# Feed-forward preparations placed inside the attention's last sequence

## The edit

During the last sequence (b = B - 1) VectorE computes the norms of the 28 tiles that are ready, the rows of sequence 0 and both parts of w1; ScalarE makes the rounded copy of w1 and copies sequence 0's transposes, which TensorE makes in slot 9. Between the last sequence and `body(B, ...)` each engine runs a new `next_stage`: VectorE and ScalarE make the parts of sequence 0, ScalarE loads the GELU table, TensorE runs the first layer of sequence 0. Behind the attention only the last four tiles are normed. The parts of w1 and of x get memory that isn't shared with the attention; `wout` and `hidT` move into memory that is, so the load of `wout` is issued after the last `h2_ready`, ahead of the class gather.

```diff
-SHARED = 2 * 2 * NH * T
+SHARED = B * T // 4 + 2 * D + 14 * TC * D
...
-        wout = late_part(NATOM, HT, D)
-        hidT = late_part(HT, 2, NCLS, B)
+        w1_cut = late_part(2, HID)
...
+        wout = sb("wout", [P, NATOM, HT, D])
+        hidT = sb("hidT", [P, HT, 2, NCLS, B])
...  phase_b
             body(B - 1, 1, True, True, False, False)
+            next_stage()
             body(B, 0, False, True, False, False)
...  SyncE
             load(w2[:, :, :], "w2", "ffn_in")
-            load(wout[:, :, :, :], "wout", "wout_in")
...
             sp.wait_ge(s["h2_ready"], B)
+            load(wout[:, :, :, :], "wout", "wout_in")
             h_seq = h[:, :, :].rearrange("p (b c) d -> p b c d", c=TC)
             for n in range(NCLS):
                 sp.dma_start(hcls[n * B:(n + 1) * B, :], h_seq[n:n + 1, :, 0, :])\
...  ScalarE, slot
+                if isinstance(b, int) and b == B - 1 and k == 7:
+                    act.wait_ge(s["w_cuts"], 1)
+                    act.activation(w1_hi[:, :, :], w1_cut, ACT.Copy).then_inc(s["w_highs"], 1)
+                if isinstance(b, int) and b == B - 1 and k == 11:
+                    transposed(0)
...
-            phase_b(act, slot)
-            act.preload_act_table(ACT.Gelu)
-            act.wait_ge(s["w_cuts"], 1)
-            act.activation(w1_hi[:, :, :], w1_cut, ACT.Copy).then_inc(s["w_highs"], 1)
...
-            transposed(0)
-            x_high(0)
+            def next_stage():
+                x_high(0)
+                act.preload_act_table(ACT.Gelu)
+            phase_b(act, slot, next_stage)
...  VectorE, slot
+                if isinstance(b, int) and b == B - 1 and k == 3:
+                    dve.wait_ge(s["h2_ready"], B - 2)
+                    variances(EPS_LN, slice(0, TC * (B - 2)))
+                if isinstance(b, int) and b == B - 1 and k == 5:
+                    roots(slice(0, TC * (B - 2)))
+                    rows_of(0)
+                if isinstance(b, int) and b == B - 1 and k == 6:
+                    dve.wait_ge(s["ffn_in"], 64)
+                    dve.tensor_scalar(w1_cut.bitcast(I32), w1[:, :, :].bitcast(I32), MASK, None,
+                                      ALU.bitwise_and).then_inc(s["w_cuts"], 1)
+                if isinstance(b, int) and b == B - 1 and k == 9:
+                    dve.wait_ge(s["w_cuts"], 1)
+                    dve.tensor_tensor(w1_lo[:, :, :], w1[:, :, :], w1_cut, ALU.subtract)\
+                        .then_inc(s["w_lows"], 1)
                 if k % HG == 0:
                     sums(b, k, now, ahead)
...
-            phase_b(dve, slot, loops)
-            dve.wait_ge(s["h2_ready"], B)
-            variances(EPS_LN)
-            roots()
-            (the two instructions on w1, as above)
-            rows_of(0)
-            x_parts(0)
+            def next_stage():
+                x_parts(0)
+                rows_of(1)
+            phase_b(dve, slot, next_stage, loops)
+            dve.wait_ge(s["h2_ready"], B)
+            last_tiles = slice(TC * (B - 2), TILES)
+            variances(EPS_LN, last_tiles)
+            roots(last_tiles)
             class_rows()
             def step(b, r, more, before):
                 if more:
-                    rows_of(b + 1)
+                    if not isinstance(b, int) or b:
+                        rows_of(b + 1)
                     x_parts(b + 1)
...  TensorE, slot
+                if isinstance(b, int) and b == B - 1 and k == 9:
+                    pe.wait_ge(s["h2_ready"], B - 1)
+                    transposes(0)
...
-            phase_b(pe, slot)
-            pe.wait_ge(s["w_lows"], 1)
-            pe.wait_ge(s["w_highs"], 1)
+            def next_stage():
+                pe.wait_ge(s["w_lows"], 1)
+                pe.wait_ge(s["w_highs"], 1)
+                pe.wait_ge(s["s_min"], B * NH)
+                first(0, 0)
+            phase_b(pe, slot, next_stage)
+            pe.wait_ge(s["h2_ready"], B)
...
-            transposes(0)
             def step(b, r, more, before):
-                first(b, r)
+                if not isinstance(b, int) or b:
+                    first(b, r)
                 if more:
                     transposes(b + 1)
```

More of the change, by code:

```diff
@@ L137, in tower @@
         xT = sb("xT", [P, 2, T])
+        w1_hi, w1_lo = (sb(n, [P, 2, HID], F32R) for n in ("w1_hi", "w1_lo"))
+        x_hi, x_lo = (sb(n, [P, 2, T], F32R) for n in ("x_hi", "x_lo"))
+        x_cut = sb("x_cut", [P, 2, T])
         ids = sb("ids", [P, NIDS, TILES], I32)
@@ L156, in tower @@
         gT = late[:, 0:2 * HT * T].rearrange("p (r n t) -> p r n t", r=2, n=HT)
-        w1_cut = late[:, 2 * HT * T:2 * HT * T + 2 * HID].rearrange("p (t n) -> p t n", t=2)
         b2 = sb("b2", [P, D])
@@ L226, in tower @@
             oT = sb_b("oT", [P, GRP, T])
-        w1_hi, w1_lo = (sb(n, [P, 2, HID], F32R) for n in ("w1_hi", "w1_lo"))
-        x_hi, x_lo = (sb(n, [P, 2, T], F32R) for n in ("x_hi", "x_lo"))
-        x_cut = sb("x_cut", [P, 2, T])
+        wout = sb("wout", [P, NATOM, HT, D])
+        hidT = sb("hidT", [P, HT, 2, NCLS, B])
         psum = ctx.enter_context(nc.psum_tensor("psum", [P, 8, 512], F32))
@@ L268, in tower, with phase_b @@
         NORM_ODD = {1: (0,), 3: (1,), 4: (2,), 8: (3,), 9: (4,)}
-        def phase_b(eng, slot, before_loop=None):
+        def phase_b(eng, slot, next_stage, before_loop=None):
             def body(b, r, now, before, ahead, ahead2):
```

## What the kernel has to compute

```python
h = embedding(...)                                   # (16, 256, 192)
h = h + attention(layernorm(h))                      # 12 heads of 16, softmax over 256 keys
x = layernorm(h)
patch = gelu(x[:, 6:] @ fc1_w.T + fc1_b) @ fc2_w.T + fc2_b          # 192 -> 768 -> 192
cls = x[:, :6]
gates = softmax(l2norm(cls) . l2norm(gate_pair) + balance_bias)     # two routes
hid = gelu(cls @ atom_in_w.T + atom_in_b)                           # five atoms
cand = hid[source atom] @ atom_out_w[target atom].T + atom_out_b
h = h + concat([cand[chosen route] * gates[chosen route], patch])
```

## Baseline

| what | value |
|---|---|
| time, median of 3 runs | 717.4 us (717.16 to 719.98) |
| the profiled execution: its time, its span | 716.62 us, 714.8 us |
| busy share of the span: PE, DVE, ACT | 83%, 63%, 57% |
| stretch 520 to 529 us: PE, DVE, ACT busy, of 9.0 us | 1.84, 6.58, 1.90 us |
| granted clock of PE, 529 to 545, 545 to 560, 560 to 580, 600 to 620 us | 0.74, 0.70, 0.62, 1.00 |

### Its profile

The page is one execution under the profiler, slowest core; times in us unless marked ns, Lnnn a source line. Parts: engine busy times, 40 slices in busy tenths (PEclk is TensorE's granted clock), DMA queues, the critical chain, the costliest instruction groups (busy, mean ns, idle before and its releaser), DMA issues.

```text
span 714.8 us, 15683 instructions
## 1 busy us (share of the span) xinstructions
PE 595.1 (83%) x4646; PEld 486.3 (68%) x4646; DVE 453.9 (63%) x1811; ACT 406.6 (57%) x1276; POOL 214.3 (30%) x147
## 2 busy tenths in 40 slices
PE   1342679789999799899999999998738999999996
PEld 0111466567767577677767767766538999999996
DVE  4666496798898887797797797665665033333322
ACT  1652149387687486787787787688723033333330
POOL 6568745766777676610000000000000000000001
PEclk9995789899999999999999999999978599999999
DMA  1633586555565555631211221222420000000000
GB/s 39 143 44 50 96 259 146 85 87 96 99 103 99 99 94 87 109 70 46 62 50 45 58 65 35 54 66 54 143 94 1 1 12 23 23 27 23 22 22 26
DMA packets 89348, 49.22 MB, mean 69 GB/s; under 512 B 60092, under 2 KB 88396, under 8 KB 89048
## 3 DMA queue, kind: packets, MB, share of 16 engines
q1 hardware_dynamic: 70616, 36.01, 18.7%
q0 software_dynamic: 18688, 12.67, 14.0%
HBM read 32.98 MB, written 15.58 MB: 68 GB/s over the span
## 4 chain that ended last, share of the span: by engine, by line
PE 57%; DVE 14%; ACT 11%; issue 7%; DMA 5%; SPq 4%; ACTq 0%; DVEq 0%
PE psum L1085 10%; PE psum L1243 9%; PE psum L1253 9%; PE psum L1151 5%; ACT prob L527 4%; PE psum L1106 4%; PE psum L1208 4%; PE psum L1076 4%; DMA rel_terms<-r_sb 4%; PE psum L1289 3%; PE psum L1138 3%; SPq L395 2%; DVE shared L683 2%; DVE prob L802 2%; ACT late L536 2%
## 5 line engine op out<-in xcount | busy, mean ns | idle before, releaser
L527 ACT ACTIVATE prob<-prob,smin 128x256 f32<-128x256 f32 x384 | 192.4, 515 | 1.5 <-DVE smin L802 1.5
L802 DVE CUSTOM_DVE_ANT_0 prob<-psum,near 128x256 f32<-128x256 f32 x384 | 142.4, 419 | 46.3 <-PE psum L1076 33.5
L1106 PE MATMUL psum<-ident,prob 128*128 128x128 f32 x768 | 117.9, 276 | 24.8 <-ACT late L536 17.3
L1106 PEld LDWEIGHTS psum<-ident,prob 128*128 128x128 f32 x768 | 89.5, 141 | 43.5 <-issue 14.1
L536 ACT ACTIVATE late<-psum 128x512 f32<-128x512 f32 x128 | 76.4, 597 | 17.4 <-PE psum L1106 17.4
L483 POOL DMA_DIRECT2D by_row<-shared x2 | 1.1, 576 | 273.3 <-DVEq L982 273.3
L527 ACT ACTIVATION_READ_ACCUMULATOR prob<-prob,smin 128x1 f32 x384 | 79.7, 208 | 0.0
L636 ACT ACTIVATE late<-psum 128x512 f32<-128x512 f32 x48 | 28.7, 597 | 81.8 <-PE psum L1243 81.8
L1253 PE MATMUL psum<-shared,late 128*128 128x192 f32 x384 | 66.8, 332 | 0.0
L1253 PEld LDWEIGHTS psum<-shared,late 128*128 128x128 f32 x384 | 63.6, 194 | 0.3 <-issue 0.3
L1085 PE MATMUL psum<-xT,wk 128*128 128x256 f32 x192 | 51.2, 405 | 12.1 <-ACT kT L560 12.1
(11 more groups left out here) (148 smaller groups left out, 1083.1 us busy)
## 6 DMA issues: line engine op xcount, KB each, us to landing
rel_terms<-r_sb SPq DMA_DIRECT2D x48, 252.0 KB, 2.1
near<-rel_terms SPq DMA_DIRECT2D x384, 24.0 KB
near<-in_win SPq DMA_DIRECT2D x1, 3840.0 KB, 12.6
shared<-in_wout SPq DMA_DIRECT2D x1, 2880.0 KB, 13.4
out_y<-h SPq DMA_DIRECT2D x16, 96.0 KB
out_y<-h SPq DMA_DIRECT2D x16, 91.5 KB
shared<-in_w SPq DMA_DIRECT2D x1, 768.0 KB, 4.5
shared<-in_w SPq DMA_DIRECT2D x1, 576.0 KB, 5.5
```

The lines of the kernel that those rows point to most:

```text
L527: ins = act.activation(prob[:, m, c, :], prob[:, m, c, :], ACT.Exp, bias=smin[:, m, c:c + 1], scale=-1.0, accum_out=rsum[:, g, c, hg:hg + 1])
L802: last = dve.tensor_tensor_reduce(prob[:, m, c, :], psum[:, S0 + hg, c * T:(c + 1) * T], rel[:, g, c, hg, REL_AT[c]:REL_AT[c] + T], 1.0, B ...
L1106: last = nc.tensor.transpose(psum[:, T0 + k % 2, t * T + c * P:t * T + (c + 1) * P], prob[:, k % RING, c, t * P:(t + 1) * P], ident[:, :])
```

## Timing with the edit

New time over old: 1.0058, so slower.

The changed kernel takes 722.71 us (median of 11 runs, 720.37 to 726.38) against 719.03 us for the kernel before (11 runs, 717.15 to 722.48). The ratio is 1.0058, with a 95% interval of 1.0034 to 1.0081: about 4.2 us slower. The profiled execution took 722.41 us, with a span of 720.6 us.

The account below looks back on a forecast made before the run. Nothing throughput-bound: one chain through VectorE, ScalarE and TensorE sets the time. T later by 8.7 us, sequence 1's start by about 9, plus 1.5 for the clock: 717.4 + 10.5, predicted 728 us, range 719 to 736.

Parts of the forecast that it names:

- the stretch from T to the first layer of sequence 1: Behind the attention: gather near T + 14.5, class rows 3.4 us, parts and restart 1.3, so T + 19.2 against T + 18.9.
- the price of wout's load: On the load queue: a store behind wout reached its reader after 13.9 us instead of 2.1; charged to the class gather.
- The delay of the gather: After T: the class gather, now behind wout on the same queue, arrives near T + 14.5 us.
- T moves out: At the attention's end: extra work before the last rows are ready moves T later by about 8.7 us.
- The last heads: Last sequence: about 5 us of VectorE work before its last score sums and ScalarE's 1.5 us copy delay them 4 us.
- The first layer of sequence 0: On TensorE before the last head group's outputs: 4.55 us, plus about 1.2 for parts, less 1.1 of existing wait.
- The lower clock behind the gap: After TensorE idles some 20 us ahead of sequence 1, matmuls run at a lower clock: 1.5 us added.

## Looking back

### Why the prediction had the direction and not the size

The prediction was 728 us, 10.5 us slower; 722.71 was measured, by the ratio about 4.2 us slower. Below, T is the moment at which the attention's last rows are ready, R the statistics of the last but one sequence's residual. Of the 10.5 us, 8.7 were for a later T, 0.3 for the stretch from T to the first layer of sequence 1, 1.5 for the lower clock behind it, and nothing for the attention. The traces before and after, 5.8 us apart, show +11.2, -3.6, +1.6 and, from the start to R, -3.4 (two executions of the same program differ by nearly as much there, so the size of the last rests on the ratio below). So two terms failed, and part of their error was hidden by luck, since T came later than forecast.

**The step that failed: the price of wout's load was counted where the load goes, and put at nothing where it left.** The prediction took from the trace that a store behind the load of wout (2,880 KB) reached its reader after 13.9 us, and charged that to the class gather, the six transfers that now stand behind wout. The same row said that wout cost the attention something in its old place, at the attention's start, and that the change takes it away from there; the sum had no such term. With wout's load moved behind the class gather alone, in the kernel before, the kernel took 715.76 us, a ratio of 0.9933 (0.9906 to 0.9961): 4.8 us gained. In the changed kernel's trace the score sums that waited for the stored terms start at 112.39 us in place of 117.92, and the attention's first residual statistics at 137.9 in place of 143.3.

**The delay of the gather: right mechanism, too large by 4 us.** The prediction had the gather in at T + 14.5 us; the class norm, which waits for it, starts at T + 10.7. The 13.9 us held the loads of w1 and w2 too, which were issued just ahead of wout: behind those two alone the store's reader came after 8.2 us. The load of wout after T landed 9.5 us after its issue. So T to the first layer of sequence 1 fell from 18.85 to 15.25 us, where 19.2 was predicted. That the queue holds the gather is shown: with the gather issued ahead of wout, and nothing else changed, the norm starts at T + 5.3 and the time is 4.3 us lower (ratio 0.9998 against 1.0058).

**T moves out: right, and more than forecast.** 8.7 us were predicted; against R, T came 11.2 us later. The last heads were 4.0 late, as predicted. The first layer of sequence 0, which now stands on TensorE in front of the last head group's outputs, was put at 4.65 us net: 4.55 for a layer at the full clock, 1.2 for its parts, less 1.1 of a wait already there. The outputs started 7.35 us after the last copy of the probabilities in place of 0.15, a cost of 7.2. The 1.1 didn't come off, because the parts are made only after that copy; and the layer took 5.97 us at a granted clock of 0.71. The second varies with the execution: in the trace with only the gather moved ahead, whose program is the same up to T, the layer took 4.46 us at 1.00 and the outputs came 5.84 us after the copy. With that layer alone moved behind the outputs and the projection the kernel took 716.77 us, a ratio of 0.9962 (0.9934 to 0.9989), by the ratios 6.9 us less than the changed kernel.

**The lower clock behind the gap: right.** 1.5 us were added; the first layer of sequence 1 took 6.2 us in place of 4.55, and from its start to the end of the span it is 1.6 us longer (2.1 to 3.1 longer in the traces of the three kernels that vary the changed one). The Trainium skill, page "TensorE: Matmul & The Clock Gate", section "What's actually happening", says that the throttled state is the default and that activity releases it; the trace agrees, with 0.50 granted over the idle stretch of 535 to 545 us and 0.70 over the layer behind it.

**The main cause of the measured outcome.** Two placements in the changed kernel each cost as much as the whole loss of 4.2 us or more: the first layer of sequence 0 ahead of the outputs that set T (6.9 us, by moving it alone behind them) and wout ahead of the class gather (4.3 us, by swapping the two alone). The 4.8 us gained at the attention's start covered part of it. The ratios lie on a chain of three steps, which sum to the change; the intervals of the ratios leave 2 to 3 us on each. wout off the attention's start: 1 to 0.9933, 4.8 us faster. The preparations and the first layer in the last sequence, with the gather still first: 0.9933 to 0.9998, 4.7 us slower. wout ahead of the gather: 0.9998 to 1.0058, 4.3 us slower. In the traces of the middle step's two kernels the stretch from T to the first layer of sequence 1 lost 9.5 us (19.33 to 9.88) while the stretch from R to T grew by 9.9 (14.16 to 24.05): work was moved from one side of a serial point to the other, and what it won behind T it lost ahead of T. Another 3.1 us were lost from the first layer of sequence 1 to the end (172.9 to 176.0), where that layer starts at the lower clock.

What stays open: how the middle step's 4.7 us divide between the late heads, the layer's place, the clock and the new places in memory, which no run tried alone. Moving VectorE's preparations behind its last sums brought the heads 3.0 us forward and T only 0.4; the layer started 1.45 earlier and ran 1.1 longer. The 6.9 us for the layer's place were measured with VectorE waiting 8 us for the gather behind T; with the gather first it waits 2.6, and no kernel had both repairs, so what they give together isn't known. Why TensorE's clock fell in the last heads in one execution and less in another is open too.

### What to carry to other kernels

When a large load moves on a queue, price both places: what it will hold up where it goes, and what it held up where it was; read the second from the trace as carefully as the first. Work that fills a gap is free only on the gap's own side of the event that ends it: moving the same first layer from ahead of the last outputs to behind them, under a wait that was there anyway, was worth 6.9 us. And where small transfers that something waits for share a queue with a load that is needed much later, issue the small ones first.

### What the runs showed of the hardware

Two things were not expected. A landing time in the profile includes what stands in front on the queue: the six gathers of 12 KB landed after 2.0 us (median) before the change, after 7.4 us behind the load of wout, and after 2.0 again with the gather put ahead of wout and nothing else changed. The load of wout itself landed after 13.4 us in the kernel before, with 1,344 KB of other loads issued just ahead, and after 9.5 in the changed kernel, where nothing was issued just ahead; there other traffic differs between the two places as well, so how much of the 3.9 us is the queue isn't shown.

And the records of TensorE can be full while the granted clock is at the lower level. From 554 to 578 us in the changed kernel TensorE ran the class rows' hidden layer, matmuls of 32 and 48 columns, and then went on to matmuls of 192 and 256; three stretches of its trace:

```profile
555.00:560.00 5.00, 5.00 (x33) 5.00 (x32) 4.36 (x19) 0.00 (x0) 0.00 (x0) 0.67 0.00 0
560.00:565.00 5.00, 5.00 (x25) 5.00 (x25) 0.60 (x3) 0.49 (x1) 0.00 (x0) 0.50 0.00 0
...
580.00:585.00 5.00, 5.00 (x35) 5.00 (x34) 1.55 (x4) 1.70 (x3) 0.00 (x0) 0.94 0.00 0
```

The records fill all of the 5 us each time, and the clock is at the lower level in the middle one (the ends of matmuls are modelled in the profile, so full records don't prove an engine without gaps). From 560 to 580 us it stays at 0.50, and the kernel before shows the same from 555 to 575 us, around the end of its own hidden layer, so it has no part in the change.
